# A decoder layer with selective scan, attention and routed experts: new places for the background work, and the experts' transfers issued from other engines

**Profiler page.** The page is one execution under the profiler, slowest core; times in us unless marked ns, Lnnn a source line. Parts: engine busy times, 40 slices in busy tenths (PEclk is TensorE's granted clock), DMA queues, the critical chain, the costliest instruction groups (busy, mean ns, idle before and its releaser), DMA issues.

```text
span 3310.9 us, 46835 instructions
## 1 busy us (share of the span) xinstructions
PE 2796.6 (84%) x15574; PEld 2062.1 (62%) x15575; DVE 2236.8 (68%) x3115; ACT 1970.6 (60%) x3283; POOL 1911.3 (58%) x2023
## 2 busy tenths in 40 slices
PE   3788888888888888888898887898996888888985
PEld 1566666666666666666676675556666665666664
DVE  2788898898899889889889983544445332333337
ACT  4888988988888888888887872322331111111114
POOL 1688888888789888778788883011100233333336
PEclk8899999999999999999999999999996899999998
DMA  3011111111111111111111111011102122222114
GB/s 89 26 36 36 36 46 42 43 45 46 55 33 46 42 37 42 39 39 42 39 51 57 43 49 61 3 49 51 39 1 92 38 76 105 76 76 76 48 46 153
DMA packets 115073, 169.63 MB, mean 51 GB/s; under 512 B 16035, under 2 KB 71587, under 8 KB 114883
## 3 DMA queue, kind: packets, MB, share of 16 engines
q1 hardware_dynamic: 96562, 124.63, 12.1%
q0 software_dynamic: 14992, 40.81, 3.5%
q10 hardware_dynamic: 3328, 1.76, 0.2%
HBM read 131.20 MB, written 26.48 MB: 48 GB/s over the span
## 4 chain that ended last, share of the span: by engine, by line
PE 46%; DVE 19%; ACT 15%; issue 8%; DMA 6%; POOL 4%; SPq 1%; POOLq 0%; DVEq 0%; ACTq 0%
PE psD L1188 9%; DVE arena L1740 9%; PE psD L1306 7%; PE psA L1323 5%; PE psD L1529 5%; ACT arena L1026 4%; PE psD L1263 4%; POOL arena L801 3%; PE psA L1188 2%; ACT arena L1016 2%; DVE arena L1697 2%; PE psD L1400 2%; DMA read_w_sb<-arena 2%; PE psD L1273 2%; PE psD L1421 2%
## 5 line engine op out<-in xcount | busy, mean ns | idle before, releaser
L801 POOL TENSOR_TENSOR arena<-arena 128x512 f32<-128x512 f32 x1024 | 1120.2, 1113 | 10.5 <-POOL carry L797 0.2
L1306 PE MATMUL psD<-ident,arena 128*128 128x128 f32 x4096 | 664.2, 286 | 243.8 <-DVE arena L1740 224.4
L1306 PEld LDWEIGHTS psD<-ident,arena 128*128 128x128 f32 x4096 | 472.6, 145 | 533.5 <-issue 254.9
L1026 ACT ACTIVATE arena<-arena,negA 128x512 f32<-128x512 f32 x1024 | 708.0, 712 | 5.5 <-DVE arena L1740 4.6
L1740 DVE TENSOR_TENSOR_SCAN arena<-arena,carry,psD 128x512 f32<-128x512 f32 x512 | 638.5, 1269 | 62.0 <-PE psA L1323 49.3
L1740 DVE TENSOR_TENSOR_SCAN arena<-arena,psD 128x512 f32<-128x512 f32 x512 | 608.6, 1209 | 82.9 <-PE psA L1323 57.7
L1323 PE MATMUL psA<-ident,arena 128*128 128x128 f32 x4096 | 633.2, 278 | 10.5 <-POOL arena L801 10.4
L1323 PEld LDWEIGHTS psA<-ident,arena 128*128 128x128 f32 x4096 | 491.2, 144 | 22.3 <-POOL arena L801 20.8
L1016 ACT ACTIVATE arena<-arena,bc 128x512 f32<-128x512 f32 x640 | 455.0, 711 | 83.6 <-PE psD L1306 83.5
L785 POOL TENSOR_SCALAR arena<-arena,bc 128x512 f32<-128x512 f32 x384 | 293.6, 765 | 298.4 <-PE psD L1306 290.0
L1188 PE MATMUL psD<-arena 128*128 128x512 f32 (+4 forms) x1128 | 418.3, 513 | 53.6 <-POOL strip L748 31.0
(11 more groups left out here) (244 smaller groups left out, 3783.9 us busy)
## 6 DMA issues: line engine op xcount, KB each, us to landing
arena<-c_dram SPq DMA_DIRECT2D x256, 256.0 KB, 3.3
arena<-in_W POOLq DMA_DIRECT2D x16, 1024.0 KB, 7.1
write_w_sb<-write_w_sb SPq DMA_DIRECT2D x72, 128.0 KB, 2.0
arena<-in_x SPq DMA_DIRECT2D x8, 1024.0 KB, 7.1
arena<-ys_dram SPq DMA_DIRECT2D x16, 512.0 KB, 5.1
arena<-x_dram SPq DMA_DIRECT2D x7, 1024.0 KB, 6.5
x_dram<-arena SPq DMA_DIRECT2D x8, 512.0 KB, 3.2
o_dram<-arena SPq DMA_DIRECT2D x32, 128.0 KB, 1.7
```

What stands on the lines that cost most here:

```text
L801: pool.tensor_tensor(h_ring[:, c % H_SLOTS, :], h_ring[:, c % H_SLOTS, :], c_rows[:, v % C_SLOTS, :], ALU.mult).then_inc(c_weighed, 1)
L1026: act.activation(da_ring[:, c % DA_SLOTS, :], dt[:, i % 2, f, :], ACT.Exp, scale=negA[:, f, n:n + 1]).then_inc(da_ready, 1)
L1306: mm = pe.transpose(psD[:, c % FILL_BANKS, j * P:(j + 1) * P], g[:, (c // KI) % 2, j, c % KI * P:(c % KI + 1) * P], ident[:, :])
```

**Starting point.**

| What | Value |
|---|---|
| median of 3 runs | 3331.9 us |
| profiled execution, its own time | 3312.47 us |
| its span | 3310.9 us |
| TensorE busy | 2796.6 us (84%) |
| VectorE busy | 2236.8 us (68%) |
| ScalarE busy | 1970.6 us (60%) |
| GpSimd busy | 1911.3 us (58%) |
| scan loop, about 165 to 2130 us of the span: share of TensorE, VectorE, ScalarE, GpSimd from 1000 to 1500 us | 86%, 88%, 87%, 84% |
| experts, about 2590 to 3225 us: matmuls of the second product (line 1529), 16 a tile | 1120 |
| VectorE copy of 128 x 1 row numbers (line 1944) | 0.14 us |
| mean granted clock of TensorE | 0.948 |

**Computes.**

```python
# 1. two Mamba blocks (state 16, inner width 512), then a chunked memory read
out1 = mb(rmsnorm(x, norm1_w));  x1 = x + out1
out2 = memory_attend(mb(rmsnorm(x1, norm2_w)), ...)
x = _layernorm(x + (x1 + out2))
# a Mamba block: in_proj, causal convolution over 4 steps, silu, x_proj -> dt, B, C, softplus(dt), then
def step(h, ins):
    d_t, B_t, C_t, u_t = ins
    dA = jnp.exp(d_t[:, :, None] * A)
    h = h * dA + (d_t * u_t)[:, :, None] * B_t[:, None, :]
    y = jnp.einsum('bds,bs->bd', h, C_t)
y = (ys + xm * D_ssm) * silu(res);  return y @ out_w.T + out_b
# 2. cross attention, 16 heads, 64 context rows
x = _layernorm(x + xattn(x, ctx))
# 3. top-2 of 8 experts per token
top2_vals, top2_idx = jax.lax.top_k(x @ Wg + bg, 2);  scores = softmax(top2_vals)
y_e = gelu(x @ W1[e] + b1[e]) @ W2[e] + b2[e]
x = _layernorm(x + sum over the two experts of score * y_e) * gamma + beta
```

**Modification.** The tables of turns get other values, in nearly all stages. In the experts, VectorE copies the row numbers of the next gather as well as those of the scatter, GpSimd runs one loop over all tiles without the small transfer, issues the gather before it waits for the tile's result, and gives `y_free` when the gather and the scatter have both landed; ScalarE issues the loads of the weights, expert 0 before the routing and expert e + 1 in the first tile of expert e. The first two groups of diagonals for the last part are made before the loop over tiles.

```diff
-        NORM = -74
-        XNT = [-72, -70]
-        XNT_OUT = [-70, -60]
-        IN = [(-59, -58), (-57, -54), (-52, -52), (-50, -50)]
-        TAP = [-57, -53, -52, -48]
-        HALO = -76
-        SILU_CONV = -43
-        XD = (-42, -42, -42, -41)
-        XD_OUT = -41
-        BCT = -38
-        Z = [-37, -35, -34, -31]
-        Z_OUT = [-36, -34, -33, -30]
-        SMALL = [-31, -30, -28, -25]
-        SLOPE = [-36, -29, -24, -23]
-        LOGS = -27
-        SERIES = [-27, -27, -19, -18]
-        REPLACE = [-25, -23, -15, -15]
-        FINISH = [-23, -21, -13, -9]
-        TIMES = [-22, -19, -10, -9]
-        UT = [-20, -16, -10, -9]
-        UT_OUT = [-19, -16, -8, -8]
-        SQUARE = [-120, -114, -106, -98]
-        RMS_LOG = -95
-        RMS = -87
-        XB = -21
-        OPEN = [4, 7, 7, 9]
-        GATE = [(38, 39), (42, 42), (43, 49), (49, 52)]
-        GATE_OUT = [42, 43, 50, 52]
-        KEEP_Y = [68, 69, 71, 71]
-        TURN = [82, 90, 94, 98]
-        TURN_OUT = [88, 91, 95, 100]
-        MO = [(89, 90), (93, 93), (96, 97), (100, 101)]
-        MO_OUT = [92, 94, 98, 103]
+        XNT = [-67, -64]
+        XNT_OUT = [-64, -62]
+        IN = [(-61, -60), (-54, -54), (-52, -51), (-50, -49)]
+        TAP = [-57, -52, -49, -47]
+        HALO = -59
+        SILU_CONV = -44
+        XD = (-44, -44, -43, -42)
+        XD_OUT = -40
+        BCT = -39
+        Z = [-38, -35, -34, -32]
+        Z_OUT = [-37, -34, -32, -31]
+        SMALL = [-26, -26, -21, -19]
+        SLOPE = [-36, -30, -25, -21]
+        LOGS = -28
+        SERIES = [-26, -25, -21, -19]
+        REPLACE = [-25, -23, -18, -15]
+        FINISH = [-23, -20, -15, -9]
+        TIMES = [-21, -19, -11, -9]
+        UT = [-20, -18, -9, -9]
+        UT_OUT = [-19, -18, -8, -7]
+        SQUARE = [-119, -115, -107, -102]
+        RMS_LOG = -79
+        RMS = -77
+        XB = -29
+        OPEN = [6, 7, 7, 8]
+        GATE = [(38, 39), (40, 43), (45, 49), (47, 51)]
+        GATE_OUT = [42, 43, 50, 57]
+        KEEP_Y = [67, 70, 71, 72]
+        TURN = [82, 88, 97, 98]
+        TURN_OUT = [83, 90, 98, 99]
+        MO = [(83, 83), (92, 93), (98, 99), (100, 102)]
+        MO_OUT = [87, 94, 102, 105]
...
@@ GpSimd
+                pool.wait_ge(normed, JT * (i + 1))
                 pool.tensor_tensor(rows, rows, out_b_sb[:, :].unsqueeze(1).broadcast_to([P, JT, D]), ALU.add)
...
-            for e in range(2):
-                load_expert(pool, e, e)
...
-            def keep_results(e):
-                first, end = expert_tiles(pool, e)
-                with pool.Fori(first, end) as i:
-                    pool.wait_ge(xs_loaded, i * 16 + 16 * LEAD)
-                    pool.dma_start(token_now, token_of[:, bass.ds(i + LEAD, 1)]).then_inc(token_moved, 16)
-                    pool.wait_ge(token_moved, i * 16 + 16)
-                    pool.indirect_dma_start(stage, None, x2_rows, bass.IndirectOffsetOnAxis(token_now, 0)).then_inc(gathered, 16)
-                    pool.wait_ge(pair_ready, i + 1)
-                    pool.wait_ge(y_ready, i + 2)
-                    pool.indirect_dma_start(ys_dram, bass.IndirectOffsetOnAxis(pair_now, 0), y_out, None).then_inc(y_stored, 16)
-                    pool.wait_ge(y_stored, i * 16 + 16)
-                    pool.sem_inc(y_free, 1)
-                return end
...
-                    end = keep_results(pair * 2 + r)
-                    pool.wait_ge(y_ready, end + 1)
-                    load_expert(pool, pair * 2 + (r + 2), r)
...
+            pool.wait_ge(route_step, WEIGHT_STEP)
             for grp in range(2):
                 diagonals(grp)
+            tiles = pool.value_load(bound[0:1, E:E + 1], min_val=FEWEST, max_val=TILES)
+            with pool.Fori(0, tiles) as i:
+                pool.wait_ge(rows_ready, i * 2 + 2)
+                pool.wait_ge(xs_loaded, i * 16 + 16 * LEAD)
+                pool.indirect_dma_start(stage, None, x2_rows, bass.IndirectOffsetOnAxis(token_now, 0)).then_inc(gathered, 16)
+                pool.wait_ge(y_ready, i + 2)
+                pool.indirect_dma_start(ys_dram, bass.IndirectOffsetOnAxis(pair_now, 0), y_out, None).then_inc(y_stored, 16)
+                pool.wait_ge(gathered, i * 16 + 16 * (LEAD + 1))
+                pool.wait_ge(y_stored, i * 16 + 16)
+                pool.sem_inc(y_free, 1)
@@ ScalarE
+            act.wait_ge(ln_done, B * 2 * TT)
+            load_expert(act, 0, 0)
...
+            def expert_of(e, r, later=True):
+                first, end = expert_tiles(act, e)
+                gelu(first)
+                tile_turned(first + 1)
+                if later:
+                    act.wait_ge(y_ready, first + 1)
+                    load_expert(act, e + 1, 1 - r)
+                with act.Fori(first, end - 1) as i:
+                    gelu(i, 1)
+                    tile_turned(i + 2)
@@ VectorE
             def add_b2(i, r, d=0):
                 dve.wait_ge(y_free, i + (d + 1))
-                dve.tensor_copy(pair_now, pair_of[:, bass.ds(i + d, 1)]).then_inc(pair_ready, 1)
+                dve.tensor_copy(token_now, token_of[:, bass.ds(i + (d + LEAD), 1)]).then_inc(rows_ready, 1)
+                dve.tensor_copy(pair_now, pair_of[:, bass.ds(i + d, 1)]).then_inc(rows_ready, 1)
                 dve.wait_ge(y_full, i + (d + 1))
                 dve.tensor_tensor(y_out, psD[:, 2, 0:D], b2_sb[:, r, :], ALU.add).then_inc(y_ready, 1)
```

More of the change, by code:

```diff
@@ L358, in decoder_layer @@
         gathered = sem("gathered")
-        token_moved = sem("token_moved")
         one_hot = sem("one_hot")
@@ L372, in decoder_layer @@
         y_stored = sem("y_stored")
-        pair_ready = sem("pair_ready")
+        rows_ready = sem("rows_ready")
         y_free = sem("y_free")
@@ L543, in decoder_layer @@
         SEL_STEP = GAP_STEP + NT + 4
+        WEIGHT_STEP = SEL_STEP + 3
         def sums_of(grp, t):
@@ L849, in _ @@
                     .then_inc(gathered, 16)
-            def keep_results(e):
-                first, end = expert_tiles(pool, e)
-                with pool.Fori(first, end) as i:
-                    pool.wait_ge(xs_loaded, i * 16 + 16 * LEAD)
-                    alone(pool)
-                    pool.dma_start(token_now, token_of[:, bass.ds(i + LEAD, 1)]).then_inc(token_moved, 16)
-                    pool.wait_ge(token_moved, i * 16 + 16)
-                    alone(pool)
-                    pool.indirect_dma_start(stage, None, x2_rows, bass.IndirectOffsetOnAxis(token_now, 0)).then_inc(gathered, 16)
-                    pool.wait_ge(pair_ready, i + 1)
-                    alone(pool)
-                    pool.wait_ge(y_ready, i + 2)
-                    alone(pool)
-                    pool.indirect_dma_start(ys_dram, bass.IndirectOffsetOnAxis(pair_now, 0), y_out, None).then_inc(y_stored, 16)
-                    pool.wait_ge(y_stored, i * 16 + 16)
-                    alone(pool)
-                    pool.sem_inc(y_free, 1)
-                return end
-            with pool.Fori(0, E // 2 - 1) as pair:
-                for r in range(2):
-                    end = keep_results(pair * 2 + r)
-                    pool.wait_ge(y_ready, end + 1)
-                    alone(pool)
-                    load_expert(pool, pair * 2 + (r + 2), r)
-            for e in range(E - 2, E):
-                keep_results(e)
             def diagonals(grp):
@@ L888, in diagonals @@
                                            1.0, ALU.mult, ALU.mult).then_inc(dg_ready, 1)
+            pool.wait_ge(route_step, WEIGHT_STEP)
             for grp in range(2):
                 diagonals(grp)
+            tiles = pool.value_load(bound[0:1, E:E + 1], min_val=FEWEST, max_val=TILES)
+            with pool.Fori(0, tiles) as i:
+                pool.wait_ge(rows_ready, i * 2 + 2)
+                alone(pool)
+                pool.wait_ge(xs_loaded, i * 16 + 16 * LEAD)
+                alone(pool)
+                pool.indirect_dma_start(stage, None, x2_rows, bass.IndirectOffsetOnAxis(token_now, 0)).then_inc(gathered, 16)
+                pool.wait_ge(y_ready, i + 2)
+                alone(pool)
+                pool.indirect_dma_start(ys_dram, bass.IndirectOffsetOnAxis(pair_now, 0), y_out, None).then_inc(y_stored, 16)
+                pool.wait_ge(gathered, i * 16 + 16 * (LEAD + 1))
+                alone(pool)
+                pool.wait_ge(y_stored, i * 16 + 16)
+                alone(pool)
+                pool.sem_inc(y_free, 1)
             for grp in range(FG):
@@ L1131, in _ @@
             act.wait_ge(routed, 1)
-            with act.Fori(0, E // 2) as pair:
-                for r in range(2):
[L1134 to L1139, removed]
+            def expert_of(e, r, later=True):
[4 more added lines that the diff above has]
+                    act.wait_ge(y_ready, first + 1)
+                    alone(act)
+                    load_expert(act, e + 1, 1 - r)
+                with act.Fori(first, end - 1) as i:
+                    gelu(i, 1)
+                    tile_turned(i + 2)
```

(5 more changed lines are left out.)

**Estimate beforehand.** It took TensorE to pace the experts at 8.03 us a tile once GpSimd's wait goes, and the scan loop's work to stay the same. 3331.9 - 47 (experts) - 10 (scan loop) was given as about 3273 us, range 3230 to 3312.

**After the run.** Run time went down by 2.8%.

The changed kernel takes 3242.83 us (median of 4 runs, 3221.34 to 3244.53) against 3333.66 us (median of 4, 3310.31 to 3337.08): ratio 0.9724, 95% interval 0.9673 to 0.9776, so 91 us less, where 59 were forecast.

The account below looks back on a forecast made before the run.

Parts of the forecast that it names:

- The pace of the experts and their loss: Experts: TensorE sets 8.03 us a tile; about 57 us are lost behind GpSimd's small transfer, 47 us come off.
- the changes of expert: Experts: where weights and rows share the queues, 10 us of the 57 us lost were expected to stay.
- Issuing the gather before the result's write: Experts, GpSimd's order: counted as part of the change behind the 47 us, with no size of its own.
- Taking the loads off GpSimd's order: Experts: moving the weights' loads off GpSimd was counted within the 47 us, with no size of its own.
- The turns: Scan loop: same work, waits of TensorE and VectorE shifted rather than removed; 10 us less, either sign possible.
- The sum: Whole kernel: 3331.9 us less 47 for the experts and 10 for the scan loop, given as about 3273 us.
- The strongest way to the other side: Experts and loop: later y_free costs 1 us a tile, colliding turns 1% of the loop; about 3365 us, held unlikely.
- Its second half: Scan loop: turns that collide with the scans could cost 1% of the loop; part of the case held unlikely.

**Why the prediction was right, and which term was too small.**

**The main cause.** Of the 91 us, 49 come from the experts and 34 from the scan loop, with 6 from the start and 4 from the end. The experts' 49 come from one thing, the 512-byte transfer of row numbers taken out of GpSimd's serial order: with that alone done, and the loads of weights still on GpSimd, the experts took 569.3 us against 619.8 before, and the whole kernel 0.9844 of its time; the complete experts' part gave 570.2 us and 0.985. The loop's 34 come from the tables of turns: with these alone changed the loop took 1873.1 us against 1903.1.

**The pace of the experts and their loss: right in kind, and close by luck.** The prediction held that TensorE sets a step of 8.03 us, that about 57 us are lost in groups of tiles to GpSimd's wait for the small transfer, and that 47 come off. The step after is 7.98 us and 49.3 us came off. Two errors in it cancelled: between the two starts that it read lie 68 steps, not 69, so 65 us were lost; and the changes of expert keep 17 us, not 10 (seven pairs of steps at 18.4 us in place of 16). It also took the whole loss for waiting. The same 2354 matmuls of the stretch were busy for 571.8 us before and 554.8 after, at a granted clock of 0.97 and 1.00, so 17 of the 49 us are the slower clock behind each long pause.

**Issuing the gather before the result's write: no change at all.** The prediction counted this to the change, but the kernel before already had this order, as the profile of its GpSimd shows (gather at 2699.74 us, write at 2701.04). What the new loop adds is that the buffer is given free only after both.

**Taking the loads off GpSimd's order: not needed.** It was told as a part of the gain. The loads moved alone, with the small transfer kept, left the experts at 603.7 us, ratio 0.9966, with an interval (0.9931 to 1.0001) that reaches 1; on top of the copied row numbers the move changed nothing (569.3 and 570.2 us). In the kernel before it was the small transfer that fell behind 2.7 MB of weights and took up to 5.8 us. With the loads on ScalarE it was SyncE's copy of the gathered rows, up to 7.3 us where 2.0 is usual. What helps is one transfer less to wait for in each tile, whichever one the weights delay.

**The turns: the mis-sized term.** The prediction gave them 10 us, on the ground that "new positions shift these waits rather than remove them", and took 5% of TensorE's and VectorE's waits. With the turns alone changed the kernel took 3289.75 us against 3331.34 (0.9896), the loop 1873.1 us against 1903.1, and the start 6.8 us less. The ground was not wrong: TensorE's idle time in the loop was 265.7 us before and 263.5 after. What fell is its busy time for the same instructions, from 1637.4 to 1605.6 us, and the prediction had put that at nothing ("work is the same"). How much of this is the granted clock (0.97 and 0.98) and how much closer packing is not shown. The length of the loop does not follow the clock: with the five tables of the leaving old and all else new it was at 0.98 too, and 75 us longer.

Where the tables act is shown chunk by chunk (a chunk is one scan, an item 64 of them). In eight chunks of one item TensorE was busy for 18.74 of 18.85 us; one leaving, one turn and most of a projection moved out, and the stretch fell to 13.15 us (a leaving is a part of the last projection of a finished item, a turn the transposing ahead of it). The leaving and the projection now stand in the eight chunks ahead, which grew by 2.6 us and not by 5.5. That they cost less there because the leaving fills TensorE's time ahead of the projection's wait for silu, and because silu comes some 2 us earlier, fits the order of time in the item that was read, but is argued and not shown. So is the reason why crowding costs anything: the scans have two banks of fills, so a crowded stretch makes VectorE wait.

**The sum and the other side.** The terms of the sum, 3331.9 less 47 and 10, give 3275 us and not 3273. The strongest way to the other side was that giving `y_free` only after both gather and write would cost 1 us a tile. It cost nothing: the step is 7.98 us. Its price was also added up wrongly: 70 tiles at 1 us and about 20 us for the loop on top of 3331.9 are some 3420 us and not 3365. Its second half, turns that collide with the scans, was a real danger: with five of the tables at their old values the loop was 42 us longer than in the kernel before, and with only the middle group new (from the projection x to dt, B, C on) it was 71 us longer.

**What stays open.** How much the tables of the gate, of opening the sums (OPEN) and of the added bias (XB) give was not tried alone. With the norm, input and halo tables put back the loop was 1892.3 us, with gate, OPEN and XB put back as well 1898.4: about 6 us, little more than the 4 us between two traces of equal tables. All kernels with a part of the tables were executed once, so their small differences say little; those of 16 us and more stand clear.

**What to carry to other kernels.**

Where engines work in fixed orders with few buffers between them, read the busy time of the stretch and not of the loop: a stretch in which one engine is 99% busy sets the pace there though the loop's average is 86%. Tables of turns are one object: parts of a good set made the loop 71, 42 and 16 us longer, the whole 34 us shorter. A small transfer that an engine waits for costs what it takes under the heaviest load beside it: if any engine with a moment to spare can copy the same bytes, 0.14 us there replaced up to 6 us here. And a pause of TensorE costs more than its length: in the experts 32 us of pauses took 17 us of slower matmuls with them.

**What the runs showed of the hardware.**

The 512-byte transfer took 1.6 us at least and 5.8 us at most to land, the most behind loads of 1 MB; with these on ScalarE's queue one took 6.1 us, and the 128 KB copy on SyncE's queue up to 7.3 us against a median of 2.0. The Trainium skill, "DMA: Bandwidth & Descriptors", section "Anatomy of one DMA — SWDGE (gpsimd) path", gives a transfer issued from GpSimd a fixed cost of about 2 us, whatever its size; the median here, 1.7 us, is near it, and the trace adds what a busy neighbour makes of it.

In the experts of the kernel before, TensorE had four pauses of 5.4 to 6.0 us, each behind a load of weights. The 16 second products behind them took 4.7 to 6.2 us where 3.46 is usual; with the pauses gone no such group does.

The time between the loop and the experts goes with TensorE's clock, in code that was not changed. In the eleven traces it is 600.7 and 604.0 us in two and 623.7 to 626.9 in nine, whatever tables or experts' code the kernel had. The logits of the routing, before and after (columns as above; the granted clock is the third number from the right):

```profile
2503.00:2526.00 23.00, 23.00 (x168) 23.00 (x166) 0.68 (x3) 7.29 (x13) 1.28 (x3) 0.79 0.74 294
```

```profile
2478.00:2510.00 32.00, 31.84 (x166) 31.74 (x164) 0.80 (x4) 7.33 (x12) 0.00 (x0) 0.55 0.34 123
```

At 0.55 nearly all of the logits ran at the lower level of 1.2 GHz (1.0 is 2.4 GHz), though TensorE was busy for 31.84 of 32 us. The stretch took 9 us more, and what stands between it and the loop, the attention rounds above all, about 15 us more; 9 us at the end of one such round have a granted clock of 1.00 before and 0.81 after. The kernel with the experts' part alone has the same code as the changed kernel here and took 604.0 us, with 0.78 in its logits, so it is not the change that decides. What does was not tried.
